# Second attention of a decoder layer: softmax along the keys' partition instead of along the free axis, on eight cores

## The chip, the cores and the metric

One Trainium2 chip; all eight cores run the same program, each on one batch element of the input. The metric is the device time in microseconds of the slowest core. TensorE is called PE, VectorE DVE, ScalarE ACT, GpSimd POOL, SyncE SP.

## The reference, cut to what matters

A decoder layer with pre-norm: self-attention with relative positions, cross-attention on a context of 120 rows, and a soft mixture of eight experts. The change touches the cross-attention. All is float32, `x` is (8, 256, 256), 16 heads of 16 features.

```python
def softmax_one(x, axis=-1):
    m = jnp.max(x, axis=axis, keepdims=True)
    e = jnp.exp(x - m)
    return e / (jnp.exp(-m) * 0 + 1.0 + jnp.sum(e, axis=axis, keepdims=True))
...
qh = (q @ Wq.T + bq)...; kh = (kv @ Wk.T + bk)...; vh = (kv @ Wv.T + bv)...   # kv: 120 rows
attn = softmax_one(jnp.einsum('bhqd,bhkd->bhqk', qh * scale, kh), axis=-1)
x = jnp.einsum('bhqk,bhkd->bhqd', attn, vh)
return x.transpose(0, 2, 1, 3).reshape(B, Nq, D) @ Wp.T + bp
```

## The kernel before

The layer of one batch element (256 tokens in two tiles of 128, `T = 2`; 256 features in two chunks, `C = 2`) is written out by hand as one instruction stream per engine, and semaphores tie the streams together. The order of the calls at the end of each engine's block is the schedule; nothing is reordered by a planner. SBUF and the eight PSUM banks are assigned by hand.

The first attention takes 16 steps `g` (`PAIRS`), two in a `unit_scores`: relative scores (three fp32r products each, L112 to L114) and content scores (L1224) on PE, `maximum` on DVE (L860), `exponentials` on ACT (L565), `inverse` on DVE (L867), `normalise` on POOL (L388), `transpose_prob` on PE (L1283), `copy_prob` on DVE or ACT (L878, L603), `contexts` on PE (L1312), `projection` (L1336), `residual` and the layer norm's statistics on DVE, `inverse_std` on POOL, `normed_t` (L1138) and `queries2` (L1365) on PE.

The second attention is steps 16 to 23: in each, 128 tokens by four heads by 120 keys. Tokens lie on the partitions. `scores(g)` (L1261) is one product of 480 columns on 64 rows, with keys spread by head (`keys_by_head` on POOL, ahead of time). Then per step `maximum` (128x480), the exponential of the negated maximum (L563) and `one_and_zero` on POOL (L394), four exponentials of 120 columns with an accumulated sum each (L565), `inverse` (L871, L873), `normalise` (L388), four transposes (L1286), a copy (L878 or L603). Two steps make a chunk of eight heads; `contexts(1, t, c)` multiplies value columns by the transposed probabilities, in four column groups of PE, and `copy_ctx`, `projection`, `residual` follow. The third layer norm (`statistics(2, t)`, `scales` on POOL L399, `routed` L890 to L896) leads to the router and the experts, which take about half of the time.

PE's clock has two levels; dummy products (`keep_warm`, L1130) stand where PE would idle behind the last projection. SP loads all weights; `b2` and the experts 2 to 4 are issued once the first attention's scores and contexts are done (L350 to L354).

Of the kernel before, what the change touches and what calls it, by code (L numbers as in the profile page):

```python
# [13 lines left out]
F32 = mybir.dt.float32  # L14
# [20 lines left out]
GH = 4  # L35
STEPS2 = T * H // GH
STEPS = PAIRS + STEPS2
LAG = 2
# [6 lines left out]
ACT_COPIES = (1, 2, 3, 11, 13, 15, 19, 22, 23)  # L45
# [13 lines left out]
    "cross_kv": (("xwk", C * D), ("xbk", C), ("xwv", C * D), ("xbv", D)),  # L59
# [67 lines left out]
def decoder_layer(nc, a, out):  # L127
# [3 lines left out]

    def pair_of_banks(i):
        return psum[:, i:i + 2, :].rearrange("p a n -> p (a n)")
# [22 lines left out]
    neg_max, exp_neg_max, sums, den, rsum = (keep.sb(n, [P, ROWS, GH]) for n in ("neg_max", "exp_neg_max", "sums", "den", "rsum"))  # L156
# [28 lines left out]
    prob_t2 = Memory(nc, keep.at + 4 * unit).sb("prob_t2", [SK, H, S])  # L185
# [14 lines left out]
    xbq, xbk, xbv, xbp = (part[n] for n in ("xbq", "xbk", "xbv", "xbp"))  # L200
    xbq_scaled = second.sb("xbqs", [P, C])
    con, kt2 = second.sb("con", [P, C, SK]), second.sb("kt2", [P, C, SK])
    k_by_head, vz2 = second.sb("k_by_head", [P, C, QUAD, SK]), second.sb("vz2", [SK, 2, D])
# [26 lines left out]
    def w2_of(e):  # L230
# [9 lines left out]
    k_spread, stored, zeros_set = sems("k_spread stored zeros_set")  # L240
    consts_set, vz_clear, vz2_clear = sems("consts_set vz_clear vz2_clear")
# [5 lines left out]
    s_psum, max_ready, exp_neg_ready, one_ready, exp_ready, rsum_ready, norm_ready, norm_ready_act, pt_psum, pt_ready, pt_ready_act = sems(  # L247
        "s_psum max_ready exp_neg_ready one_ready exp_ready rsum_ready norm_ready norm_ready_act pt_psum pt_ready pt_ready_act")
# [11 lines left out]
    def tile(m):  # L260

        per_tile = STEPS2 // T
        return m // per_tile, m // (HC // GH) % C, m % (HC // GH)
# [17 lines left out]
    def swapped_banks(t):  # L281

        return bank[2 * t].rearrange("p (a c n b i) -> p c n a b i", a=2, c=C, b=2, i=QB)

    def score_bank(g):

        return bank[(0, 1, 6, 7)[g % 4] if g < PAIRS else (1, 6, 7, 0)[g % 4]]

    def prob_places(g):

        from_ = bank[2 + g % 2]
        if g < PAIRS:
            t, u, a = g // (PAIRS // T), g // 2 % (UNITS // T), g % 2
            return (prob_t[:, t].rearrange("p k h (u s a i) -> p u a (k h) s i", s=2, a=2, i=QB)[:, u, a], from_.rearrange("p (x s i) -> p x s i", s=2, i=QB))
        t, c, q = tile(g - PAIRS)
        h = c * HC + q * GH
        return prob_t2[:, h:h + GH, t * P:(t + 1) * P], from_[0:SK, :].rearrange("p (h i) -> p h i", h=GH)

    def query_bank(t, o):

        return bank[(5, 0)[o]][:, :P] if t == 0 else bank[5][:, o * P:(o + 1) * P]

    def context_bank(layer, t, c=0):

        return bank[1 - c if (layer, t) == (1, T - 1) else 4].rearrange("p (c n) -> p c n", c=C)

    def slot_bank(j):

        return bank[(4, 5, 1, 6)[j]]
# [13 lines left out]
    with ctx, nc.Block() as block:  # L323
# [41 lines left out]
        def _(pool):  # L365
# [15 lines left out]
            def normalise(g):  # L381

                pool.wait_ge(rsum_ready, g + 1)
                groups, size = (2, S) if g < PAIRS else (GH, SK)

                own = slice(GH // 2 if g == STEPS - 1 else 0, groups)
                rows = prob[:, g % ROWS, :groups * size].rearrange("p (s j) -> p s j", s=groups)[:, own]
                nc.gpsimd.tensor_tensor(rows, rows, along(rsum[:, g % ROWS, own], "p (s a) -> p s a", (P, own.stop - own.start, size), a=1),  # L388
                                        ALU.mult).then_inc(norm_ready, 1)
# [16 lines left out]
            def keys_by_head(h):  # L406

                if h == 0:
                    pool.wait_ge(k2_ready, 1)
                shape = (P, C, SK)  # L410
                nc.gpsimd.tensor_tensor(k_by_head[:, :, h], kt2[:], along(quad_mask[:, h:h + 1], "p (a b) -> p a b", shape, a=1), ALU.mult).then_inc(k_spread, 1)

            nc.gpsimd.memset(vz[:], 0.0).then_inc(vz_clear, 1)
            nc.gpsimd.memset(vz2[:], 0.0).then_inc(vz2_clear, 1)
# [24 lines left out]
            mask_queries(1, 3)  # L439
            normalise(0)  # L440
            normalise(1)
            normalise(2)
            normalise(3)
            pool.wait_ge(out_in, DMA)
            add_bias(bo, 0, 0)
            add_bias(bo, 0, 1)
            normalise(4)
            keys_by_head(0)
            keys_by_head(1)
            normalise(5)  # L450
            keys_by_head(2)
            keys_by_head(3)
            normalise(6)
            normalise(7)
            slot_roots(0)
            normalise(8)
            normalise(9)
            slot_roots(1)
            normalise(10)
            normalise(11)  # L460
            normalise(12)
            normalise(13)
            normalise(14)
            inverse_std(1, 0)
            normalise(15)
            pool.wait_ge(xq_in, DMA)
            add_bias(xbp, 1, 0)
            one_and_zero(16)
            inverse_std(1, 1)
            normalise(16)  # L470
            one_and_zero(17)
            add_bias(xbp, 1, 1)
            normalise(17)
            one_and_zero(18)
            normalise(18)
            one_and_zero(19)
            normalise(19)
            one_and_zero(20)
            normalise(20)
            one_and_zero(21)  # L480
            normalise(21)
            one_and_zero(22)
            normalise(22)
            one_and_zero(23)
            normalise(23)
# [19 lines left out]
        def _(act):  # L505
            for t in range(T):
                act.wait_ge(xt_psum, t + 1)
                nc.scalar.copy(xt[:, :, t * P:(t + 1) * P], bank[2 * t][:, :D].rearrange("p (c n) -> p c n", c=C)).then_inc(xt_ready, 1)

            def queries_t(t):  # L510

                act.wait_ge(qt_psum, t + 1)
                for b in range(2):
                    m = nc.scalar.copy(qt[:, :, t * PAIRS:(t + 1) * PAIRS].rearrange("p c (n b) i -> p c n b i", b=2)[:, :, :, b],
                                       bank[2 * t].rearrange("p (a c n b i) -> p a c n b i", a=2, c=C, b=2, i=QB)[:, b, :, :, b])
                m.then_inc(qt_ready, 1)
# [25 lines left out]
            for c in range(C):  # L542
                m = nc.scalar.activation(kt[:, c, :], bank[2][:, c * S:(c + 1) * S], ACT.Identity, bias=bk_scaled[:, c:c + 1], scale=SCALE)
# [4 lines left out]
            def context_keys():  # L548

                act.wait_ge(k2_psum, 1)  # L550
                for c in range(C):
                    m = nc.scalar.activation(kt2[:, c, :], bank[4][:, c * SK:(c + 1) * SK], ACT.Identity, bias=xbk[:, c:c + 1])
                m.then_inc(k2_ready, 1)

            def exponentials(g):
# [5 lines left out]
                groups, size = (2, S) if g < PAIRS else (GH, SK)  # L561
                if g >= PAIRS:
                    nc.scalar.activation(exp_neg_max[:, r, :], neg_max[:, r, :], ACT.Exp).then_inc(exp_neg_ready, 1)  # L563
                for s in range(groups):
                    m = nc.scalar.activation(prob[:, r, s * size:(s + 1) * size], score_bank(g)[:, s * size:(s + 1) * size], ACT.Exp,  # L565
# [3 lines left out]
            def copy_ctx():  # L569

                act.wait_ge(ctx_psum, 1)
                nc.scalar.copy(ctx_t[:, :, :P], context_bank(0, 0)[:, :, :P]).then_inc(ctx_ready, 1)

            def copy_last_ctx(c):
                act.wait_ge(ctx_psum, 2 * T + c)

                act.wait_ge(out_psum, T)
                cols = slice((T - 1) * P, T * P)
                nc.scalar.copy(ctx_t[:, c, cols], context_bank(1, T - 1, c)[:, c, cols]).then_inc(ctx_ready, 1)

            def queries2():

                act.wait_ge(bias_scaled, 2)
                for c in range(C):
                    act.wait_ge(q2_psum, c + 1)
                    nc.scalar.activation(qt2[:, c, :P], query_bank(0, c), ACT.Identity, bias=xbq_scaled[:, c:c + 1], scale=SCALE).then_inc(q2_ready, 1)

            def split_xn3(t):
# [3 lines left out]
                act.wait_ge(ctx_psum, 2 * T - 1 + C)  # L592
# [36 lines left out]
            def normalise_last():  # L629

                act.wait_ge(rsum_ready, STEPS)
                r = (STEPS - 1) % ROWS
                for s in range(GH // 2):
                    rows = prob[:, r, s * SK:(s + 1) * SK]
                    m = nc.scalar.activation(rows, rows, ACT.Copy, scale=rsum[:, r, s:s + 1])
                m.then_inc(norm_ready_act, 1)

            queries_t(1)
            act.wait_ge(qt_ready, T)
            queries_by_head(0)  # L640
            queries_by_position(1, 0)
            queries_by_head(1)
            queries_by_position(1, 1)
# [989 lines left out]
```

## Time and profile before

| | |
|---|---|
| median of 3 runs | 172.03 us (171.74 to 172.68) |
| the profiled execution: time, span of its slowest core | 170.88 us, 169.1 us |
| spans of the eight cores | 166.6 to 169.1 us |
| PE, PE weight loads | 92%, 79% of the span |
| ACT, DVE, POOL | 65%, 58%, 50% |
| HBM read | 22.51 MB |

Busy shares are of the slowest core's span. A matmul's duration includes its way through the array, so neighbouring matmuls overlap; how fast PE issues is read from groups in the chain ("x4" in 0.44 us). A float32 product is two issues. Weight loads have rows of their own (PEld) and overlap with products.

### The profile page before, as it was taken

The page shows a single profiled execution, that of the slowest core. Times are in us where ns is not written, and L with a number is a line of the kernel's source. Part 1 is how long each engine was busy: PE and PEld are TensorE (multiplying, and loading weights), DVE is VectorE, ACT ScalarE, POOL GpSimd, SP SyncE. Part 2 cuts the span into 40 slices and gives each one's busy share as a digit, 9 for nine tenths or more (in the row PEclk, how much of TensorE's full clock was granted, in tenths as well). Part 3 has the DMA queues.
Part 4 walks back from the last instruction along what each step waited for, and adds up shares of the span by engine and source line. Part 5 has one row for each costly group of instructions (what it writes and reads, how often), then busy time and mean ns, then how long its engine had stood idle before and what let it go on. Part 6 is the DMA issues. An engine that isn't in the chain of part 4 may idle for free.

```text
span 169.1 us, 4011 instructions; the slowest of 8 cores (166.6 to 169.1 us)
## 1 busy us (share of the span) xinstructions
PE 155.2 (92%) x1552; PEld 134.0 (79%) x1552; DVE 98.3 (58%) x225; ACT 109.6 (65%) x340; POOL 85.1 (50%) x76
## 2 busy tenths in 40 slices
PE   7699899999999794958899899998999999999993
PEld 7579577777868654526489799998999999999992
DVE  2388976267488958574563886576451433614352
ACT  3186667998657549295313992799978578685700
POOL 4279345984825406466131002991469385583900
PEclk9999999999999998796999999999999999999999
DMA  5999999800000029999960000000299986000001
GB/s 76 238 295 291 319 307 311 268 12 0 4 0 4 2 35 335 257 284 280 334 224 0 0 4 0 4 0 0 102 275 313 307 273 227 0 0 4 0 0 62
DMA packets 13842, 23.02 MB, mean 136 GB/s; under 512 B 768, under 2 KB 10880, under 8 KB 13696
## 3 DMA queue, kind: packets, MB, share of 16 engines
q1 hardware_dynamic: 13824, 22.77, 44.5%
q8 instruction: 12, 0.20, 0.5%
q14 instruction: 6, 0.05, 0.1%
HBM read 22.51 MB, written 0.26 MB: 135 GB/s over the span
## 4 chain that ended last, share of the span: by engine, by line
PE 63%; DVE 12%; ACT 12%; DMA 3%; issue 3%; POOL 3%; DVEq 1%; SPq 1%
PE banks L1548 13%; PE banks L112 8%; PE banks L113 8%; PE banks L114 8%; PE banks L1224 6%; PE banks L1283 4%; PE banks L1312 3%; DMA queries<-in_queries 3%; PE banks L1286 2%; ACT col_prob L714 2%; PE banks L1261 2%; POOL prob L388 2%; DVE neg_max L860 2%; PE banks L1365 2%; ACT log L720 2%
## 5 line engine op out<-in xcount | busy, mean ns | idle before, releaser
L388 POOL TENSOR_TENSOR prob<-prob,rsum 128x512 f32<-128x512 f32 (+2 forms) x24 | 24.1, 1009 | 21.4 <-DVE rsum L867 14.7
L565 ACT ACTIVATE prob<-banks,neg_max 128x256 f32<-128x256 f32 (+1 forms) x64 | 26.2, 435 | 6.5 <-DVE neg_max L860 6.0
L499 POOL TENSOR_TENSOR w_split_lo<-early_w,w_split_hi 128x2048 fp32r<-128x2048 f32 x4 | 19.1, 4790 | 19.1 <-DVE w_split_hi L1072 13.9
L1078 DVE TENSOR_TENSOR hid_lo<-banks,hid_hi 128x512 fp32r<-128x512 f32 x16 | 11.1, 692 | 24.7 <-ACT hid_hi L774 24.7
L499 POOL TENSOR_TENSOR w_split_lo<-late_w,w_split_hi 128x2048 fp32r<-128x2048 f32 x4 | 18.3, 4582 | 13.2 <-ACT w_split_hi L779 13.2
L769 ACT ACTIVATE banks<-banks,lasting 128x128 f32<-128x128 f32 x64 | 17.9, 345 | 3.0 <-PE banks L1548 2.7
L112 PE MATMUL banks<-w_split_hi,hid_hi 128*128 128x256 f32 x64 | 18.7, 292 | 0.5 <-DVE hid_lo L1078 0.5
L114 PE MATMUL banks<-w_split_lo,hid_hi 128*128 128x256 f32 x64 | 18.1, 283 | 0.0
L113 PE MATMUL banks<-w_split_hi,hid_lo 128*128 128x256 f32 x64 | 18.1, 283 | 0.0
L860 DVE TENSOR_REDUCE neg_max<-banks 128x2 f32<-128x512 f32 (+1 forms) x24 | 15.6, 671 | 4.0 <-PE banks L1224 2.6
L1548 PE MATMUL banks<-inp,early_w 128*128 128x128 f32 x128 | 14.9, 275 | 0.0
L1548 PE MATMUL banks<-inp,late_w 128*128 128x128 f32 x128 | 14.9, 275 | 0.0
L1548 PEld LDWEIGHTS banks<-inp,late_w 128*128 128x128 f32 x128 | 14.6, 192 | 0.0
L1548 PEld LDWEIGHTS banks<-inp,early_w 128*128 128x128 f32 x128 | 14.6, 192 | 0.0
L565 ACT ACTIVATION_READ_ACCUMULATOR prob<-banks,neg_max 128x1 f32 x64 | 14.3, 223 | 0.0
L112 PEld LDWEIGHTS banks<-w_split_hi,hid_hi 128*128 128x128 f32 x64 | 12.3, 192 | 0.7 <-DVE hid_lo L1078 0.7
L113 PEld LDWEIGHTS banks<-w_split_hi,hid_lo 128*128 128x128 f32 x64 | 12.3, 192 | 0.0
L114 PEld LDWEIGHTS banks<-w_split_lo,hid_hi 128*128 128x128 f32 x64 | 12.2, 191 | 0.0
L1224 PE MATMUL banks<-kt,q_by_head 64*32 64x256 f32 x128 | 10.5, 388 | 0.6 <-DVE kt_swapped L850 0.6
L878 DVE COPY prob_t<-banks 128x512 f32<-128x512 f32 (+1 forms) x15 | 10.1, 682 | 0.8 <-PE banks L1286 0.4
L1224 PE MATMUL banks<-kt_swapped,q_by_head 64*32 64x256 f32 x128 | 10.5, 388 | 0.0
L112 PE MATMUL banks<-rel_hi,q_by_pos_hi 128*128 128x256 f32 x32 | 10.5, 328 | 0.0
(169 smaller groups left out, 394.2 us busy)
## 6 DMA issues: line engine op xcount, KB each, us to landing
early_w<-in_w SPq DMA_DIRECT2D x8, 1024.0 KB, 13.5
late_w<-in_w SPq DMA_DIRECT2D x8, 1024.0 KB, 14.6
slot_emb<-in_slot_embeds SPq DMA_DIRECT2D x1, 1024.0 KB, 14.2
b<-in_b SPq DMA_DIRECT2D x1, 1024.0 KB, 6.6
cross_kv<-in_cross_kv SPq DMA_DIRECT2D x1, 641.0 KB, 9.0
cross_q<-in_cross_q SPq DMA_DIRECT2D x1, 641.0 KB, 11.1
queries<-in_queries SPq DMA_DIRECT2D x1, 384.0 KB, 5.7
values<-in_values SPq DMA_DIRECT2D x1, 384.0 KB, 7.5
```

Of the source, the lines that this page charges most:

```text
L112: nc.tensor.matmul(out, a.hi, b.hi, start=start, stop=False)
L113: nc.tensor.matmul(out, a.lo, b.hi, start=False, stop=False)
L114: return nc.tensor.matmul(out, a.hi, b.lo, start=False, stop=stop)
L388: nc.gpsimd.tensor_tensor(rows, rows, along(rsum[:, g % ROWS, own], "p (s a) -> p s a", (P, own.stop - own.start, size), a=1), ALU.mult).t ...
L499: nc.gpsimd.tensor_tensor(part.lo[:], w2_of(e), part[:].hi_value(), ALU.subtract).then_inc(w2_lo, 1)
L565: m = nc.scalar.activation(prob[:, r, s * size:(s + 1) * size], score_bank(g)[:, s * size:(s + 1) * size], ACT.Exp, bias=neg_max[:, r, s:s ...
L769: m = nc.scalar.activation(hidden[:, k, :], hidden[:, k, :], ACT.Gelu, bias=b1[:, e, n * HK // 2 + k:n * HK // 2 + k + 1])
L860: nc.vector.tensor_reduce(neg_max[:, g % ROWS, :groups], score_bank(g)[:, :groups * size].rearrange("p (s j) -> p s j", s=groups), AX.X, A ...
L878: nc.vector.tensor_copy(to, transposed).then_inc(pt_ready, 1)
L1078: nc.vector.tensor_tensor(part.lo, hidden_bank(e, n), part.hi_value(), ALU.subtract).then_inc(h_lo, 1)
L1224: m = nc.tensor.matmul(score_bank(g)[rows, s * S:(s + 1) * S], q_by_head[features, chunk, n].rearrange("p h i -> p (h i)"), keys[features, ...
L1548: m = nc.tensor.matmul(bank[4 + (2 * e + n) % 4][:, k % 4 * P:(k % 4 + 1) * P], w1_of(e)[:, c, k * P:(k + 1) * P], inp[:, c, e * SLOTS:(e ...
```

## The change

The second attention is computed key by key. Per token tile `t` and chunk `c` (eight heads):
- `cross_scores`: scores by token, four products of 32 rows and 240 columns, only for the maximum; `cross_maximum` reduces 960 columns on DVE, `split_maximum` writes the maxima as a high and a low part into a tile, `transpose_max` turns it, and `max_rows_act` or `max_rows_dve` spreads it over the heads.
- `scores_by_key`: the scores again, keys on the partitions, 512 columns in each of two banks, from queries masked by head (`queries_spread`, one half on DVE, one on POOL); `subtract_max` adds the negated maximum with one more product per bank (fp32r).
- `cross_exponentials`: one ACT instruction over 1024 columns, straight to `prob_t2`; no sums, no transposes, no copies.
- Two rows are added to the keys (`KEYS = 122`): the maxima and the constants 1 and 0 are made so that the denominator is a 17th column of the context (`v_and_one`). `cross_contexts`: per head one product with 128 tokens as weights and 17 columns; `cross_normalise` divides on DVE; `turn_contexts` transposes back for the projection.

The first attention's order changes as well: banks 2, 3, 0, 1 for scores and 6, 7 for transposes, the context's keys and values and the first projection earlier, both first slot transposes together, the second half of the contexts behind the first cross scores. The third layer norm's centring (`centred`) is taken out of `routed`. The `cross_kv` pack grows by 129 columns.

```diff
-            def one_and_zero(g):
-
-                pool.wait_ge(exp_neg_ready, g - PAIRS + 1)
-                nc.gpsimd.tensor_scalar(den[:, g % ROWS, :], exp_neg_max[:, g % ROWS, :], 0.0, 1.0, ALU.mult, ALU.add).then_inc(one_ready, 1)
...
+            def queries_spread(t, c):
+                if t == 0:
+                    pool.wait_ge(q2_ready, C)
+                else:
+                    pool.wait_ge(q2_ready_dve, C)
+                    pool.wait_ge(lifted_psum, c + 1)
+                nc.gpsimd.tensor_tensor(*spread_queries(t, c), ALU.mult).then_inc(q_masked2[t * C + c], 1)
...
+            def max_rows_act(t, c):
+                act.wait_ge(rows_psum, t * C + c + 1)
+                for h in range(QUAD):
+                    m = nc.scalar.activation(max_rows[:, c, h, :], bank[4][:, :P], ACT.Copy, scale=pick[:, h:h + 1])
+                m.then_inc(rows_ready[t * C + c], 1)
...
+            def cross_exponentials(t, c):
+                k = t * C + c
+                act.wait_ge(lifted_psum, k + 1)
+                nc.scalar.activation(prob_t2[:, c * HC:(c + 1) * HC, t * P:(t + 1) * P],
+                                     pair_of_banks(lifted_banks(k))[0:KEYS, :].rearrange("p (h n) -> p h n", n=P), ACT.Exp).then_inc(exp2_ready, 1)
...
+            queries2(0)
+            copy_prob(15)
+            max_rows_act(0, 0)
+            cross_exponentials(0, 0)
+            cross_exponentials(0, 1)
+            copy_turned()
+            max_rows_act(1, 0)
+            cross_exponentials(1, 0)
+            cross_exponentials(1, 1)
+            copy_last_turned(0)
+            copy_last_turned(1)
...
+            def centred(t):
+                nc.vector.scalar_tensor_tensor(xl[:, t, :], X[:, t, :], mean_var[:, 2, t, 0:1], gamma, ALU.subtract, ALU.mult).then_inc(xl_ready, 1)
...
-                nc.vector.scalar_tensor_tensor(xn3[:, t, :], xl[:, t, :], inv[:, t:t + 1], gamma, ALU.mult, ALU.mult).then_inc(xn3_ready, 1)
+                nc.vector.tensor_scalar(xn3[:, t, :], xl[:, t, :], powers[:, t, 0:1], inv[:, t:t + 1], ALU.mult, ALU.mult).then_inc(xn3_ready, 1)
...
+            def cross_maximum(t, c):
+                dve.wait_ge(s2_psum, (t + 1) * C)
+                nc.vector.tensor_reduce(neg_max2[:, t * C + c], cross_score_banks(c).rearrange("p q (s j) -> p q s j", s=2), AX.X, ALU.max, negate=True).then_inc(max2_ready, 1)
...
+            queries_spread(0, 1)
+            cross_maximum(0, 0)
+            copy_ctx()
+            split_maximum(0, 0)
+            cross_maximum(0, 1)
+            split_maximum(0, 1)
             residual(0, 1)
             statistics(1, 1)
+            max_rows_dve(0, 1)
             layer_norm(xn2, 1, 1).then_inc(xn_ready, 1)
             copy_xt2(1)
             queries2()
+            queries_spread(1, 0)
+            cross_normalise(0, slice(0, H))
+            cross_maximum(1, 0)
+            split_maximum(1, 0)
+            cross_maximum(1, 1)
+            split_maximum(1, 1)
             residual(1, 0)
+            max_rows_dve(1, 1)
             statistics(2, 0)
+            centred(0)
             routed(0)
+            cross_normalise(1, slice(0, HC))
+            cross_normalise(1, slice(HC, H))
             residual(1, 1)
...
+            def cross_contexts(t, c):
+                k = t * C + c
+                pe.wait_ge(exp2_ready, k + 1)
...
+                for h in range(c * HC, (c + 1) * HC):
+                    m = nc.tensor.matmul(cross_context_bank(t, c)[:, h, 0:HD + 1], prob_t2[:, h, t * P:(t + 1) * P], v_and_one[:, h, :], start=True, stop=True)
+                m.then_inc(ctx2_psum, 1)
...
+            transpose_prob(14)
+            transpose_prob(15)
+            cross_scores(0, 0)
+            cross_scores(0, 1)
+            contexts(1, 0, 1, 2)
+            contexts(1, 1, 1, 2)
+            scores_by_key(0, 0)
+            transpose_max(0, 0)
             projection(0, 1)
+            subtract_max(0, 0)
+            transpose_max(0, 1)
+            scores_by_key(0, 1)
+            subtract_max(0, 1)
             normed_t(1)
+            cross_contexts(0, 0)
             queries2(1)
+            cross_contexts(0, 1)
+            cross_scores(1, 0)
+            cross_scores(1, 1)
+            turn_contexts(0)
+            scores_by_key(1, 0)
+            transpose_max(1, 0)
             projection(1, 0)
+            subtract_max(1, 0)
+            transpose_max(1, 1)
+            scores_by_key(1, 1)
+            subtract_max(1, 1)
+            cross_contexts(1, 0)
+            cross_contexts(1, 1)
+            turn_contexts(1, range(0, 1))
+            turn_contexts(1, range(1, 2))
             projection(1, 1, (0,))
             projection(1, 1, (1,))
```

## Rows read from the trace of the kernel before

**Rows 1.** The page: busy us (share) xinstructions of each engine.
```profile
PE 155.2 (92%) x1552; PEld 134.0 (79%) x1552; DVE 98.3 (58%) x225; ACT 109.6 (65%) x340; POOL 85.1 (50%) x76
```

**Rows 2.** Cores: span and mean granted PE clock.
```profile
core 1: 169.1 us, clock 0.980
...
core 7: 166.6 us, clock 0.999
```

**Rows 3.** Stages, core 1 three, core 7 last: length, engines' busy us, clock, DMA.
```profile
66.00:70.00 4.00, 3.87 (x18) 3.22 (x20) 2.84 (x9) 2.15 (x13) 2.42 (x6) 0.59 0.92 284
...
73.00:77.00 4.00, 1.36 (x9) 0.88 (x10) 2.46 (x8) 4.00 (x25) 2.29 (x4) 0.99 0.92 288
77.00:81.00 4.00, 4.00 (x29) 2.79 (x28) 1.70 (x6) 2.08 (x9) 1.73 (x3) 0.58 0.94 290
...
72.00:76.00 4.00, 1.41 (x16) 1.00 (x20) 2.28 (x10) 4.00 (x24) 2.35 (x5) 1.00 1.06 304
```

**Rows 4.** Score products, projections by line: core 7, then core 1 (ns; first, last start).
```profile
L1261 PE MATMUL banks<-k_by_head,qt x16: 562/615/667, 59.6 to 70.2; 64*128 64x480 f32 x16
...
L1336 PE MATMUL banks<-cross_q,ctx_t x8: 377/379/483, 77.5 to 81.8; 128*128 128x256 f32 x8
...
L1261 PE MATMUL banks<-k_by_head,qt x16: 562/615/1082, 60.4 to 71.8; 64*128 64x480 f32 x16
...
L1336 PE MATMUL banks<-cross_q,ctx_t x8: 377/418/634, 79.7 to 84.3; 128*128 128x256 f32 x8
```

**Rows 5.** Chain at the first attention's end, core 1: start, us, what.
```profile
50.40 0.12 PE banks L114
...
51.22 0.68 DVE neg_max L860
...
56.53 0.44 PE banks L1138 x2
```

**Rows 6.** PE: chain, timeline and weight loads, core 1 (mean ns of one).
```profile
57.40 0.44 PE banks L1283 x4
...
59.41 1.03 PE banks L1312 x64
...
60.38 1.07 PE L1261 MATMUL banks<-k_by_head,qt 64*128 64x480 f32 x4
...
L1150 PEld LDWEIGHTS banks<-values,xt 128*128 128x128 f32 x8 | 1.4, 190 | 0.2
L1312 PEld LDWEIGHTS banks<-prob_t,vz 128*32 128x32 f32 x192 | 3.6, 110 | 0.7 <-issue 0.6
```

**Rows 7.** DVE, ACT, POOL groups by form, and Gelu in the chain, core 1.
```profile
L860 DVE TENSOR_REDUCE neg_max<-banks 128x4 f32<-128x480 f32 x8 | 5.1, 647 | 1.3 <-PE banks L1261 1.3
L816 DVE TENSOR_TENSOR q_masked<-q_tok,consts 128x512 f32<-128x512 f32 x2 | 3.2, 1646 | 0.1
L1057 DVE TENSOR_REDUCE row_max<-banks 128x1 f32<-128x1024 f32 x2 | 2.3, 1216 | 0.0
...
L565 ACT ACTIVATE prob<-banks,neg_max 128x120 f32<-128x120 f32 x32 | 11.3, 395 | 0.0
L736 ACT ACTIVATE row_exp<-banks,row_max 128x1024 f32<-128x1024 f32 x2 | 2.2, 1122 | 4.2 <-DVE row_max L1057 4.2
...
111.44 1.12 ACT banks L769 x4
...
L388 POOL TENSOR_TENSOR prob<-prob,rsum 128x480 f32<-128x480 f32 x7 | 7.0, 997 | 5.3 <-DVE rsum L873 5.3
```

**Rows 8.** SP's issue of b2 (timeline), and the out pack's landing (us).
```profile
60.57 0.34 SPq L352 DMA_DIRECT2D b<-in_b  x1
...
out<-in_out SPq DMA_DIRECT2D x1, 384.0 KB, 9.4
```

**Rows 9.** Chain behind the last projection, core 1.
```profile
86.76 0.71 POOL powers L399
...
87.71 0.32 DVE xl L891
```

More of the change, by code:

```diff
@@ L560, in exponentials @@
                     act.wait_ge(pt_psum, g - ROWS + 1)
[L561 to L565, printed above, removed]
+                for s in range(2):
+                    m = nc.scalar.activation(prob[:, r, s * S:(s + 1) * S], score_bank(g)[:, s * S:(s + 1) * S], ACT.Exp,
                                              bias=neg_max[:, r, s:s + 1], accum_out=sums[:, r, s:s + 1])
@@ L974, in _ @@
             invert_slots()
+            inverse(8)
+            inverse(9)
             inverse(10)
             inverse(11)
-            split_slots(1)
+            residual(0, 0)
+            statistics(1, 0)
             maximum(12)
@@ new lines, in subtract_max @@
+            def subtract_max(t, c):
+                k = t * C + c
+                if k == 0:
+                    pe.wait_ge(spread_ready, 1)
+                pe.wait_ge(rows_ready[k], 1)
+                for b in range(2):
+                    rows = slice(b * P // 2, (b + 1) * P // 2)
+                    m = nc.tensor.matmul(bank[lifted_banks(k) + b][0:KEYS, :], spread[rows, :], max_rows[rows, c].rearrange("p h n -> p (h n)"), start=False, stop=True,
+                                         tile_position=(rows.start, 0))
+                m.then_inc(lifted_psum, 1)
@@ L1300, in contexts @@
+                for s in range(2):
+                    for t in range(T):
+                        m = nc.tensor.transpose(to[:, t, s, :, :], prob[:, g % ROWS, s * S + t * P:s * S + (t + 1) * P], ident)
+                m.then_inc(pt_psum, 1)
+            def contexts(t, c, part=0, parts=1):
+                if t == 0:
+                    pe.wait_ge(slot_lo, 1)
+                copied_probs(PAIRS // T * t + PAIRS // T // parts * (part + 1))
                 size = P // parts
                 cols = slice(t * P + part * size, t * P + (part + 1) * size)
-                key_tiles = T if layer == 0 else 1
@@ L1303, in contexts @@
                 for par in range(2):
[L1304 removed]
+                    for k in range(T):
                         for q in range(4):
                             rows, h = slice(q * 2 * HD, (q + 1) * 2 * HD), c * HC + 2 * q + par
[L1307 to L1313 removed]
@@ L1314, in contexts @@
-                if (c == C - 1 or (layer, t) == (1, T - 1)) and part == parts - 1:
-                    m.then_inc(ctx_psum, 1)
+                            m = nc.tensor.matmul(context_bank[rows, c, cols], vz[:, k, par, c * P + rows.start:c * P + rows.stop],
+                                                 prob_t[:, t, k, h, part * size:(part + 1) * size], start=(par == 0 and k == 0), stop=(par == 1 and k == T - 1),
+                                                 tile_position=(0, q * 2 * HD))
```

548 lines of the change are left out of this document (258 added, 290 removed).

## The prediction, on record before the kernel ran

> **What bounds the kernel now.** I read the page's busy shares first: TensorE (PE) is busy 92% of the span [rows 1], so a stage where it isn't busy is where time can be had. Next the cores: all run one kernel, yet the span goes from 166.6 us (core 7, clock 0.999) to 169.1 (core 1, 0.980) [rows 2]. The table of stages shows where: in the second attention, from about 60 to 84 us. On core 1 the granted clock averages 0.59 in 66 to 70 us and 0.58 in 77 to 81, a mix of its two levels, 2.4 and 1.2 GHz; ahead of the second fall, in 73 to 77, PE was busy for 1.36 us of 4. Core 7 was nearly as idle, 1.41 of 4, and kept the full clock [rows 3]. From the first score product to the last output projection the stage takes 22.2 us on core 7 (59.6 to 81.8) and 23.9 on core 1 (60.4 to 84.3) [rows 4]. So the two falls cost 1.7 us together. What the order of work costs by itself is 22.2. The work through the stage hops between engines: maximum, exponentials with accumulator reads, reciprocal, POOL's multiplication (about 1 us each), transpose, copy, context. At the end of the first attention the chain leaves PE for DVE (51.22 to 56.53 us), and comes back for the query product [rows 5].
>
> **What the change removes.** For eight steps: eight normalisations on POOL (1.0 us each), 32 transposes at 0.11 (four in 0.44; 3.5 us of PE issue), eight score products in four pairs, 0.8 us of issue a pair (3.2), and contexts in 64 issues, under twice the 1.03 us that 64 issues of half the columns took in the first attention, 1.9: 8.6 us of PE. ACT loses 32 exponentials of 120 columns with their accumulator reads (busy 11.3 us), three copies and the last normalisation. DVE loses eight maxima of 0.65, eight pairs of sum and reciprocal and five copies [rows 6, 7].
>
> **What it adds, priced by the nearest rows.** Scores twice. By token: four heads' row groups at once, 240 columns; a pair of 480-column products in two row groups has a busy time of 1.07 for two products of 0.8, so they ran together, and I take 0.4 each, 0.85 for two [rows 6]. By key: two 512-column products together, 0.85. Subtraction of the maximum: 512 columns of fp32r at the 0.12 per 256 of the relative scores, 0.22 [rows 5]. Maximum on DVE over 960 columns: 0.65 for 480 and 1.22 for 1024, so 1.15; its split into two small operations with a drain, 0.35. Rows of maxima: on ACT four activations of 128 columns, 0.28 apart as in the Gelu rows, 1.15; on DVE one 512-column operation, 0.68. Exponentials: 1.12 for 1024 columns, without the read. Masked queries: 512 columns, 1.0 on POOL as its normalisations; on DVE 0.65 as a maximum of 480, but 1.65 in the one group of this very kind (a product of two SBUF tiles with broadcasts, beside POOL's). I take 1.65 and keep both for the range [rows 6, 7].
>
> The disputed price is the new context: per quarter eight products with 128 tokens as weights and 17 columns streamed, so 16 weight loads. What is an upper bound? Loads of 128 columns take 190 ns and loads of 32 columns 110, so 0.83 ns a column above a fixed part, 107 ns for 128; and no group with 128-column weights issues faster than 0.11 us (transposes, 128-column products). Lower bound: 32-column loads in four column groups issue 0.0165 apart, 0.066 for 128 columns. So 16 issues cost 1.05 to 1.75 us; I take 1.75, the row with the same weight width [rows 6]. The Trainium skill (TensorE: Matmul & The Clock Gate, section LDWEIGHTS) says the load time is the number of weight columns over 1.2 per ns, whatever the contraction depth, 107 ns here. By that rule a quarter costs 1.7, by the low row 1.05; the rule speaks against the change, since 17 columns then cost as much as 128, and the trace's slope of 0.83 agrees with it. PE's new work is then 1.7 + 3.4 + 0.9 + 7.0 + 0.9 (eight single transposes) = 13.9 us against 8.6: PE does more, ACT and POOL less.
>
> **The sum, on core 1's axis.** *First attention.* PE issues back to back until unit 7's scores end at 51.2 and DVE takes over [rows 5]. The first projection (0.87) and one more transpose (0.44) now lie ahead of that: 52.5. In exchange layer norm and query product no longer wait for DVE's chain. PE has 5.2 us left (five transposed steps and two of slots at 0.44, the normed transpose 0.22, half the contexts 1.03, queries 0.9): 57.7. ACT is later: exponentials 14 from 53.5, 15 until 55.3, both slot roundings (0.85 each) 57.0, copy 57.5, bias and queries 58.35. First cross scores 58.4, against 60.4: 2.0 earlier. The contexts' second half (1.03), ahead of the scores before, now stands behind them.
> The parameter pack for the context grows by 129 columns, 66 KB, and POOL waits for the pack behind it two normalisations sooner; both land while PE still makes the first relative scores, so I cost them at nothing, and at 66 KB's own time, some 0.2 us, if that cover is gone. The late weights are released by the first attention's last context (b2's issue at 60.57; after, that context ends near 60.4 too): unmoved [rows 8].
> *First tile.* The products take 0.85, and with 0.27 for the array and a hop DVE could begin at 59.6; but it is at its masked queries until 58.4 + 1.65 = 60.05. Maximum (+1.15) 61.2, copy of the first attention's contexts and split (+0.65) 61.85. PE transposes the maxima, with hops 62.25; ACT spreads them (+1.15) 63.4; subtraction and hop, and the exponentials start at 63.95. In DVE's queue stand, meanwhile: second maximum and split (+1.5) 63.3, first attention's last residual and its statistics (+1.3) 64.65, the second rows (+0.65) 65.3, the layer norm 65.65. So the second subtraction ends at 65.55 and its exponentials at 66.95; the normed transpose at 65.95. Now PE is what lasts: first contexts (+1.75) 67.7, queries of the second tile (+0.9) 68.6, second contexts (+1.75) 70.35, score products (+0.85) 71.2.
> *Second tile.* DVE's masked queries run 69.2 to 70.85, then it normalises the first tile's contexts (+0.7) 71.55; maximum and split (+1.5) 73.05; transpose and hops 73.4; ACT's rows (+1.15) 74.6. Behind the second maximum and split (74.55) DVE has the residual (75.0) and the rows, 75.9, so the last subtraction ends at 76.2. Contexts then fill PE from 76.2 to 79.7 (2 x 1.75), and the last exponentials (until 77.55) are hidden behind the first of them. Array and hop 79.95, normalisation (+0.65) 80.6, one transpose 80.95, ACT's copy (+0.3) 81.25, and with its weight load the last product starts at about 81.6. Before it started at 84.3 [rows 4]: 2.7 us earlier.
> *Tail.* The third norm's centring (0.32) leaves the chain: it now lies beside POOL's power (0.71): 0.3 more [rows 9]. If DVE were not free there, it would cost its 0.3 again. Everything behind (router, experts) is unchanged and moves along.
> Together 3.0 us at full clock. That is against core 1's trace, which has two falls in it; so the plan itself is worth only 3.0 - 1.7 = 1.3, the rest is fewer falls. In my schedule PE issues 2.1 of 3.1 us in its thinnest long stretch (73.1 to 76.2), where before it was busy for 1.36 of 4 [rows 3]. I take half of the 1.7 for the slowest of eight cores, 0.85: **2.15 us**. The profiled execution took 170.88 with its span of 169.1; the median of the runs is 172.03. The median lies 1.15 above the profiled execution, and I put the gain on the median: 169.9 (168.7 for a profiled one).
>
> **Rivals.**
> 1. *The clock falls as often as before.* For: new hops of PE to ACT or DVE and back, four per tile. Against: 13.9 us of issue instead of 8.6. Gain 3.0 - 1.7 = 1.3: 170.7. Chance 0.18.
> 2. *Wide loads are cheap.* At 1.05 us a quarter three of the four lie on the chain: 3 x 0.7 = 2.1 more: 167.8. For: the low row. Against: no 128-column load so fast. Chance 0.12.
> 3. *The reordered first attention gives nothing.* ACT's queue there is tight (slots, copy, queries); any wait of a transpose on a copy goes through. The 2.0 us are lost, gain 0.15: 171.9. Chance 0.15.
> 4. *Slower: TensorE at 1.2 GHz in its long groups.* Some 10 us of PE issue lie on the chain (contexts 5.3, queries, scores, projection); each us run at half costs one more, while before the falls hit transposes and waits partly hidden. The point is 3.0 us of such issue. At 5 us: 172.03 - 3.0 + 5 = 174.0. For: core 1's two falls have a mean near 0.6 over 4 us each [rows 3]. Against: the denser stretch. Chance 0.12.
> The forecast has 0.43 with its own range of 168.4 to 171.4.
>
> **How the numbers follow.** A change under 0.5% (0.86 us) can't be told from none here. Faster: forecast 0.38, rival 1 0.14, rival 2 0.12, rival 3 0.04: 0.68. Same: 0.05 + 0.04 + 0.08: 0.17. Slower: rival 4, part of 3: 0.15. The range of 167.2 to 172.6 takes in the low load price and a lost reordering with a fall, and leaves out rival 4 and the far end of rival 2.
>
> **What would show it.** Right: cross scores near 58.4; context groups of 16 issues taking 1.75 us with loads near 190 ns; the 960-column maximum at 1.15; the last projection near 81.6; ACT and POOL shares down, PE's up in 60 to 82 us; centring beside POOL's power. Wrong: context groups near 1.05; first cross scores still at 60; clock under 0.9 over more than 3 us of contexts; DVE's masked queries as the last wait ahead of the maxima in both tiles. What would make the number wrong above all is if small hops that I priced at 0.05 to 0.1 are larger, as there are some twenty of them.

## The result, and the profile after

The change made the kernel half a per cent slower: 173.5 us (median of 20 runs), against 172.6 for the kernel before (20 runs beside them). The ratio is 1.0049, with a 95% interval of 1.0026 to 1.0072. The forecast was faster, 169.9 us, and its range ended at 172.6. The profiled execution took 174.1 us. In some executions the cores of one die run at a lower clock, whatever the kernel: the ratios and the medians of the experiments leave these out, and in the third set, where cores 4 to 7 read 0.95 or less in every execution, only cores 0 to 3 are compared.

The page's busy line answers [rows 1]. TensorE (PE) is busy for 7.6 us more, ACT for 7.8 and POOL for 6.9 less, the directions that I had given (PE's rise holds its longer durations at the lower clock too):

```profile
PE 162.8 (94%) x1568; PEld 140.6 (82%) x1568; DVE 96.4 (56%) x216; ACT 101.8 (59%) x276; POOL 78.2 (45%) x63
```

The cores answer [rows 2]. Where the slowest had 0.980, five of eight now have 0.970 or less:

```profile
core 1: 172.3 us, clock 0.958
core 2: 167.4 us, clock 0.988
core 3: 170.7 us, clock 0.967
...
core 7: 170.2 us, clock 0.968
```

Core 2 kept the full clock until 81.4 us, so it shows the new plan undisturbed. Its PE timeline (start, us, engine, line, shapes; "x16" are instructions, two for each fp32 product):

```profile
58.09 1.09 PE L1310 MATMUL banks<-k_by_parity,qt 32*128 32x240 f32 x16
...
65.62 1.86 PE L1398 MATMUL banks<-v_and_one,prob_t 122*128 122x17 f32 x16
67.33 1.14 PE L1460 MATMUL banks<-xt,cross_q 128*128 128x128 f32 x8
...
71.48 1.12 PE L1338 MATMUL banks<-q_spread,kt 64*122 64x512 f32 x4
...
76.45 3.75 PE L1398 MATMUL banks<-v_and_one,prob_t 122*128 122x17 f32 x32
80.04 0.31 PE L1412 MATMUL banks<-consts,ctx_tok 128*128 128x128 f32 x1
...
80.99 1.74 PE L1431 MATMUL banks<-cross_q,ctx_t 128*128 128x256 f32 x4
```

That is nearly the forecast's own timetable: first cross scores at 58.1 (58.4 forecast), the first quarter of the contexts in 1.71 (1.75), the last two quarters from 76.45 to 80.04 (76.2 to 79.7). The slowest core, core 1, has the same work from its cross scores on, but at another clock:

```profile
68.28 1.86 PE L1398 MATMUL banks<-v_and_one,prob_t 122*128 122x17 f32 x16
69.98 1.14 PE L1460 MATMUL banks<-xt,cross_q 128*128 128x128 f32 x8
70.96 1.92 PE L1398 MATMUL banks<-v_and_one,prob_t 122*128 122x17 f32 x16
72.81 1.98 PE L1310 MATMUL banks<-k_by_parity,qt 32*128 32x240 f32 x16
...
75.33 2.07 PE L1338 MATMUL banks<-q_spread,kt 64*122 64x512 f32 x4
...
77.60 1.91 PE L1431 MATMUL banks<-cross_q,ctx_t 128*128 128x256 f32 x4
...
85.96 1.74 PE L1431 MATMUL banks<-cross_q,ctx_t 128*128 128x256 f32 x4
```

Behind the contexts each group takes nearly double: score products 1.98 for 1.09, products by key 2.07 for 1.12, the projection 1.91 for 1.03. What did PE do ahead of such a fall? Core 7's stages, in the columns of [rows 3] (PE and PEld busy come first, the clock after POOL):

```profile
66.00:70.00 4.00, 4.00 (x38) 4.00 (x37) 1.77 (x4) 0.90 (x1) 1.08 (x2) 1.00 0.91 267
...
70.00:74.00 4.00, 4.00 (x26) 2.56 (x27) 2.06 (x5) 0.37 (x1) 0.94 (x1) 0.58 1.00 284
80.00:84.00 4.00, 3.55 (x20) 3.29 (x20) 1.32 (x5) 0.37 (x2) 0.00 (x0) 0.61 1.03 347
84.00:88.00 4.00, 4.00 (x18) 3.48 (x18) 2.07 (x7) 0.84 (x3) 1.20 (x2) 0.54 0.83 291
```

From 66 to 70 both rows, matmuls and weight loads, are busy for all 4.00 us, and at 70.6 the clock falls to 1.2 GHz. Most of this work is context products: 128 columns of weights loaded, 17 streamed. In the kernel before, the falls came after stretches in which PE mostly waited: 1.36 busy of 4 us [rows 3], and 1.52 of the 3.70 us ahead of core 1's first fall, at 66.7. So a new theory (Theory A): the contexts, though they fill PE, are what the clock falls behind.

A full stretch was not always followed by a fall. Cores 0, 2 and 5 kept their clock there until 81.4 to 82.3 us. Core 0:

```profile
66.00:70.00 4.00, 4.00 (x38) 4.00 (x38) 1.70 (x4) 0.96 (x1) 1.07 (x2) 1.00 1.00 348
70.00:74.00 4.00, 3.70 (x32) 2.34 (x32) 2.91 (x7) 0.55 (x2) 1.02 (x1) 1.00 1.03 292
```

What decides between the cores no run shows. Ahead of the later falls, at 80.9 to 86.3, PE was busy for 3.0 to 3.5 of 3.5 us.

### The profile page after: what moved, and what is told of

It is laid out like the page before. It is cut to its first block, busy times and chain, and to the rows that moved or that the text cites. A ratio compares the mean times of both kernels' runs of the same rounds, so it can differ in the third digit from the quotient of the medians.

```text
span 172.3 us, 3940 instructions; the slowest of 8 cores (167.4 to 172.3 us)
## 1 busy us (share of the span) xinstructions
PE 162.8 (94%) x1568; PEld 140.6 (82%) x1568; DVE 96.4 (56%) x216; ACT 101.8 (59%) x276; POOL 78.2 (45%) x63
## 4 chain that ended last, share of the span: by engine, by line
PE 71%; ACT 11%; DVE 9%; DMA 3%; issue 3%; SPq 1%; DVEq 0%
PE banks L1640 12%; PE banks L111 8%; PE banks L112 8%; PE banks L113 8%; PE banks L1269 6%; PE banks L1367 4%; PE banks L1398 4%; DMA queries<-in_queries 3%; PE banks L1175 3%; PE banks L1431 3%; ACT col_prob L730 2%; PE banks L1338 2%; PE banks L1195 2%; PE banks L1382 2%; DVE w_split_hi L1117 1%
## 5 line engine op out<-in xcount | busy, mean ns | idle before, releaser
L401 POOL TENSOR_TENSOR prob<-prob,rsum 128x512 f32<-128x512 f32 x16 | 16.3, 1040 | 11.8 <-DVE rsum L878 11.7
L785 ACT ACTIVATE banks<-banks,lasting 128x128 f32<-128x128 f32 x64 | 17.8, 345 | 3.0 <-PE banks L1640 2.7
L577 ACT ACTIVATE prob<-banks,neg_max 128x256 f32<-128x256 f32 x32 | 14.7, 476 | 6.4 <-DVE neg_max L874 6.4
L874 DVE TENSOR_REDUCE neg_max<-banks 128x2 f32<-128x512 f32 x16 | 10.4, 686 | 5.8 <-PE banks L1269 5.7
L1269 PE MATMUL banks<-kt,q_by_head 64*32 64x256 f32 x128 | 11.1, 388 | 0.0
L1367 PEld LDWEIGHTS banks<-consts,prob 128*128 128x128 f32 x64 | 6.9, 141 | 4.2 <-issue 2.9
L1175 PE MATMUL banks<-zeros 128*128 128x128 f32 x56 | 9.3, 337 | 1.1 <-DVE zeros L814 1.1
```

Of the source, the lines that this page charges most:

```text
L577: m = nc.scalar.activation(prob[:, r, s * S:(s + 1) * S], score_bank(g)[:, s * S:(s + 1) * S], ACT.Exp, bias=neg_max[:, r, s:s + 1], accum ...
L785: m = nc.scalar.activation(hidden[:, k, :], hidden[:, k, :], ACT.Gelu, bias=b1[:, e, n * HK // 2 + k:n * HK // 2 + k + 1])
L1175: nc.tensor.matmul(to[:, :P], zeros[:], zeros[:], start=True, stop=True)
L1269: m = nc.tensor.matmul(score_bank(g)[rows, s * S:(s + 1) * S], q_by_head[features, chunk, n].rearrange("p h i -> p (h i)"), keys[features, ...
L1367: m = nc.tensor.transpose(to[:, t, s, :, :], prob[:, g % ROWS, s * S + t * P:s * S + (t + 1) * P], ident)
```

## The experiments

Each ran in five rounds with the kernel before on the same chip; ratios are to it. Chips differ by some tenths of a per cent, so kernels of one set are compared first.

**First set.** The control is the kernel after, unchanged.

> The changed kernel as it is, on this chip, as the measure for the others. In its first runs the slowest core's granted clock was 0.957 to 0.970 and the spans of cores at equal clock agree: 166.3 us at 1.00, 167.8 at 0.988, 168.9 at 0.978, 170.4 at 0.968, 171.8 at 0.958, so each fall of the clock costs some 1.35 us. Theory A (the extra time is extra falls, and they come behind the 17-column contexts) and theory B (falls, but from PE's waits for DVE and ACT) both expect 0 to 1.3 us above the kernel before, with two falls a core on average. Theory C (the new order of work is itself slower, the clock aside) expects spans above those of the kernel before at equal clock.

Measured: 173.6 us (before 172.6), ratio 1.005 (0.9993 to 1.0107). Over its runs the clock of a core and its span go together: 15 cores with a mean clock of 0.99 have a median span of 167.7 us, 22 with 0.97 have 170.4. One hundredth of clock costs 1.35 us.

*Contexts four and seven heads wide.* The same loads in the same order, but each product streams several heads' values; what it writes beyond its own 17 columns is overwritten by the products behind it.

```
-m = matmul(cross_context_bank(t, c)[:, h, 0:HD + 1],
-           prob_t2[:, h, t * P:(t + 1) * P], v_and_one[:, h, :])
+to = min(h + 7, H)        # ctx_wide4: h + 4
+m = matmul(cross_context_bank(t, c)[:, h:to, 0:HD + 1],
+           prob_t2[:, h, t * P:(t + 1) * P], v_and_one[:, h:to, :])
```

> Each context product streams the value columns of four heads (68 columns) instead of one (17); the three neighbours' columns are overwritten by their own products, so the outputs stay. Issue should stay bound by the weight load, 0.107 us. Theory A: about half of the falls go, 1 to 1.5 us below the changed kernel. Theory B: the same time and falls within 0.3 us.

> As the one before with seven heads, 119 columns, 0.10 us of streaming under a load of 0.107 us: the context group of 16 issues stays at 1.70 to 1.85 us. Theory A: falls behind the contexts vanish, the slowest core keeps one fall or none, 2.0 to 3.5 us below the changed kernel and 1 to 2.5 us below the kernel before. Theory B and C: within 0.3 us of the changed kernel, or up to 0.3 us slower from the columns streamed.

Measured: four heads 170.4 us, ratio 0.9853 (0.9816 to 0.989); seven heads 169.8, ratio 0.9825 (0.9792 to 0.9858). Streaming up to seven times the columns made the kernel 3.9 us faster than the control, four times 3.2: both more than Theory A had expected (2.0 to 3.5 and 1 to 1.5), and theories B and C expected nothing. With four heads three cores still fall at 81 to 82 us. Core 7 of the seven-wide kernel, in 4 us stretches:

```profile
70.00:74.00 4.00, 3.67 (x28) 1.91 (x27) 3.42 (x7) 1.22 (x5) 0.35 (x1) 1.00 1.02 304
80.00:84.00 4.00, 3.53 (x26) 2.98 (x26) 2.06 (x8) 1.21 (x4) 0.90 (x2) 1.00 0.99 341
```

Its context loads (ns: least, median, most; first and last start), and its PE timeline:

```profile
L1399 PEld LDWEIGHTS banks<-v_and_one,prob_t x64: 186/192/192, 65.4 to 79.8; 122*128 122x128 f32 x64
```

```profile
65.49 1.94 PE L1399 MATMUL banks<-v_and_one,prob_t 122*128 122x119 f32 x16
67.27 1.06 PE L1461 MATMUL banks<-xt,cross_q 128*128 128x128 f32 x8
...
76.33 3.75 PE L1399 MATMUL banks<-v_and_one,prob_t 122*128 122x119 f32 x32
79.92 0.31 PE L1413 MATMUL banks<-consts,ctx_tok 128*128 128x128 f32 x1
```

The clock is 1.00 in both stretches; no core of this execution has a fall in the second attention. The two last quarters take 3.59 us from first start to the next group (76.33 to 79.92), exactly as with 17 columns (76.45 to 80.04): the streamed columns are free, and the loads, the same in both, are what is left to set the pace.

*The kernel before, kept awake.* Products of zeros, which nothing reads, in two of its waits:

```
+pe.wait_ge(exp_ready, 21)
+keep_warm(5, bank[1])
 transpose_prob(20)
+keep_warm(4, bank[1])
 transpose_prob(21)
```

> The kernel before with nine dummy products in the place where PE waits for POOL's normalisations of steps 20 and 21 (72.5 to 76.8 us), about 2 us of issue in some 3.4 us of idleness. If the fall behind that place costs what the spread of the cores says (1.5 us), the kernel before becomes 1 to 1.5 us faster and its cores read a clock above 0.988; if the dummies delay the transposes instead, it is 0 to 0.5 us slower. Theory C has no view of it.

Measured: 170.3 us, ratio 0.9858 (0.9823 to 0.9894), a gain of 2.3 us where 1 to 1.5 was expected. The old plan too was losing more than 2 us to the clock; what the change made worse was there already.

**Second set**, on another chip (before: 172.3 us).

*Seven-wide contexts in the first tile alone* (`to = min(h + (7 if t == 0 else 1), H)`).

> The kernel after with seven-wide context products for the first tile alone; the second tile's stay 17 columns wide. Theory A (a fall comes behind each run of 17-column products): the falls near 70 us go, those at 80 to 86 us stay, one per core on most cores: mean clock about 0.985, median 171.0 to 172.0, ratio to the kernel before 0.990 to 0.996. Rival E (only the first tile's group matters, as the clock then holds by itself): as the seven-wide kernel, 169.8. Rival F (only the second tile's matters): as the kernel after, 173.4 or more.

Measured: 172.4 us, ratio 1.0023 (0.9993 to 1.0052). The falls near 70 us are gone and those at 79.5 to 83.5 stay, on seven of eight cores, as Theory A said. Core 0 of this kernel:

```profile
70.00:74.00 4.00, 3.54 (x27) 1.77 (x27) 3.41 (x8) 1.36 (x5) 0.21 (x1) 1.00 1.00 299
80.00:84.00 4.00, 3.55 (x13) 2.78 (x13) 1.15 (x4) 0.92 (x4) 0.00 (x0) 0.50 0.99 344
```

The time is above the expected 0.990 to 0.996, in part because this chip's other kernels lie higher too (next). Against the next kernel, wide in both tiles, it is 2.3 us slower (the centring, the other difference of the two, is worth less than 0.1).

*Centring put back behind the root*, with seven-wide contexts:

```
-scalar_tensor_tensor(xl, X, mean, gamma, subtract, mult)   # ahead of the root
+tensor_scalar(xl, X, mean, root, subtract, mult)           # behind the root
```

> The kernel after with its contexts seven heads wide and the centring put back where it was: subtraction and scale behind the root, gamma last. My price of this edit was 0.3 us at the second tile. If it holds: 169.8 + 0.3 = 170.1, ratio to the seven-wide kernel 1.002. Rival: the tail waits for the root and not for VectorE, so nothing: 169.8.

Measured: 170.1 us, ratio 0.9897 (0.9846 to 0.9948), too wide for 0.3 us. The traces tell it. VectorE's last residual and last normalisation, core 7 of the first set's seven-wide kernel with early centring, and core 1 with it put back:

```profile
82.19 0.42 DVE L889 TENSOR_TENSOR x_res<-banks,x_res 128x256 f32<-128x256 f32 x1 [1.55 <-PE banks L1432]
...
84.71 0.21 DVE L899 TENSOR_SCALAR clamped<-powers 128x1 f32<-128x1 f32 x1 [0.26 <-POOL powers L406]
...
85.23 0.41 DVE L904 TENSOR_SCALAR xn<-xl,powers,inv 128x256 f32<-128x256 f32 x1
```

```profile
82.44 0.42 DVE L889 TENSOR_TENSOR x_res<-banks,x_res 128x256 f32<-128x256 f32 x1 [1.55 <-PE banks L1433]
...
84.77 0.21 DVE L899 TENSOR_SCALAR clamped<-powers 128x1 f32<-128x1 f32 x1 [0.51 <-POOL powers L406]
84.90 0.40 DVE L900 TENSOR_SCALAR xl<-x_res,mean_var,powers 128x256 f32<-128x256 f32 x1
85.22 0.16 DVE L902 RECIPROCAL inv<-clamped 128x1 f32<-128x1 f32 x1
85.48 0.48 DVE L905 SCALAR_TENSOR_TENSOR xn<-xl,inv,lasting 128x256 f32<-128x256 f32 x1
```

From residual to the end of the norm: 3.45 us against 3.52. Moving the centring is worth 0.07, not 0.3. Put back, it lies between the clamp and the reciprocal, and the reciprocal starts 0.45 behind the clamp (85.22) instead of 0.25 (84.96): 0.2 lost. But ahead of the clamp stands POOL's power, first with early centring, then with it put back:

```profile
83.80 0.88 POOL L406 TENSOR_TENSOR powers<-moments,exponents 128x2 f32<-128x2 f32 x1
```

```profile
84.03 0.70 POOL L406 TENSOR_TENSOR powers<-moments,exponents 128x2 f32<-128x2 f32 x1
```

Beside VectorE's early centring the power takes 0.88 us instead of 0.70, on all eight cores of both, so that the early centring pays back 0.2 there; why POOL is slower beside it no run shows.

*Zeros at the start*, in PE's waits for the first transfers, in both plans (three calls of two or three products, 10 in all).

> The kernel after with its contexts seven heads wide, and unread products of zeros in TensorE's early gaps: two behind each of the first two transposes, three more ahead of the wait for the query weights, three ahead of the wait for the queries by token. Theory A (each stretch at 1.2 GHz costs the slowest core about 1.35 us, and those left in the wide kernel are all at 7.8 to 9.4 us or at 19 us): the early ones go, most cores read 0.99 to 1.00, the median falls from 169.8 by about 0.8 to 1.3, less what the products delay (0 to 0.5): 168.5 to 169.4, ratio to the kernel before 0.975 to 0.980. Rival D (an early stretch at 1.2 GHz costs nothing, since TensorE waits for transfers there): 169.7 or more.

> The kernel before with unread products of zeros ahead of probability rows 20 and 21 and the same early products as in the wide kernel of this call. With the clock full in both, the difference between the two is what the change of plan itself is worth. My reading of the traces (first cross scores 1.5 us earlier, the stage itself 1.2 longer, tail 0.35 shorter) says 0.3 to 0.6 us for the new plan: this kernel at 169.1 to 170.0. The rival, my forecast's 1.3 us at full clock: the two stand 1.3 us or more apart.

Measured: 170.5 us (0.9896, 0.986 to 0.9932) and 170.5 us (0.9924, 0.9884 to 0.9964), both slower than expected. All 88 cores of the seven-wide kernel's runs now read 0.996 or more, yet it is no faster than its neighbour with the old tail (170.1), and its median core, 167.2 us, is later than that kernel's cores at full clock (166.6): the ten products cost 0.6. As a remedy they gave nothing. What the early falls cost stays open. With the old tail, the cores at 0.99 are 1.3 us later (167.95 against 166.6). But of the profiled ones core 3, which falls at 8.4 us, waited 1.15 us for the queries' transfer before that (first products at 8.73, against 6.54 on core 2, the fastest), so much of the 1.3 is the transfer's. And the pair does not compare the plans at full clock, as meant: five cores of the old plan still fall at 66 to 67 us.

**Third set.** Two versions of the old plan with 17 products of zeros in its three waits, which differ only in the columns that they stream:

```
 scores(19)
+keep_warm(8, bank[3])    # before_narrow: the same product with 17 columns
 normed_t(1)
 ...
+keep_warm(5, bank[1])    # and 4, ahead of rows 20 and 21, as above
```

> The kernel before, with unread 128-column products of zeros in its three waits of the second attention: eight ahead of the second tile's normed transpose, five and four ahead of the transposes of probability rows 20 and 21. It keeps the old plan and the full clock from about 20 us on. If the new plan is worth nothing at full clock (in the traces so far 68.2 us from the first relative scores by head to the transpose of the third norm in both), it equals the seven-wide kernel of this call within 0.3 us: 169.8 on a chip like the first. If my forecast's 1.3 us is right, the seven-wide kernel is 1.3 us faster than this one.

> The same seventeen products in the same places, with the same 128-column loads of weights, but each streams 17 columns. Theory A (what keeps the clock is what TensorE streams, so products of 17 columns behind full loads count like a wait): the clock falls as in the kernel before, 172 to 173 us, ratio 0.997 to 1.003. Rival (TensorE's being busy with loads keeps the clock): as the 128-column version, 169.8 to 170.3, ratio 0.986.

> The seven-wide kernel once more, for comparison on this chip with the full-clock version of the old plan: 169.8 (ratio 0.9825) as on the first chip. Against before_full: equal within 0.3 us if the plan is worth nothing at full clock, 1.3 us lower if the forecast's price of the plan holds.

Measured on cores 0 to 3, median over the runs of the slowest of the four: kernel before 170.3 us, 128 columns 167.5, 17 columns 169.3, seven-wide 168.1. The new plan is not the faster one here, as the forecast's 1.3 us would have it. Core 0 with 128 columns, then with 17:

```profile
63.00:66.00 3.00, 2.60 (x22) 2.31 (x21) 2.63 (x10) 3.00 (x20) 1.94 (x4) 1.00 1.01 310
66.00:70.00 4.00, 3.45 (x38) 2.19 (x36) 3.34 (x9) 1.75 (x11) 2.73 (x5) 1.00 0.95 258
70.00:74.00 4.00, 3.56 (x28) 2.46 (x25) 3.04 (x9) 3.79 (x24) 2.29 (x4) 1.00 1.00 294
74.00:78.00 4.00, 3.27 (x37) 2.65 (x37) 2.75 (x9) 2.68 (x16) 2.29 (x4) 1.00 1.02 310
```

```profile
63.00:66.00 3.00, 2.60 (x23) 2.32 (x22) 2.63 (x10) 3.00 (x19) 1.95 (x4) 1.00 0.75 239
66.00:70.00 4.00, 3.45 (x38) 2.19 (x36) 3.34 (x9) 1.72 (x11) 2.72 (x5) 1.00 0.97 304
70.00:74.00 4.00, 3.47 (x28) 2.46 (x25) 3.03 (x9) 3.80 (x24) 2.29 (x4) 1.00 0.98 288
74.00:78.00 4.00, 3.98 (x34) 3.12 (x34) 2.31 (x7) 2.64 (x15) 2.29 (x4) 0.60 0.98 279
```

Up to 74 us PE and PEld are busy alike in every stretch (2.60 and 2.60, 3.45 and 3.45, 3.56 and 3.47; loads 2.46 and 2.46). Then one keeps its clock, the other falls to a mean of 0.60. Five of eight cores of the narrow version have a fall between 60 and 80 us, none of the wide one. That settles the cause: nothing but the columns streamed differs between the two. The narrow products still gave back 1.0 of the 2.8 us, which I had not expected.

*The 128-column version once more, on another chip.*

> The old plan with 128-column products of zeros in its three waits, once more, for its ratio to the kernel before on a chip with both dies undisturbed. If the two plans are worth the same at full clock: ratio 0.981 to 0.987, as the seven-wide kernel's 0.9825 on its chip. If the forecast's 1.3 us holds for the new plan: 0.989 or more.

Measured: 170.6 us (before 171.8), ratio 0.9921 (0.9886 to 0.9956). That is above what I expected from equal plans and in the region that I had given to the forecast's 1.3 us. The cores speak against that reading: 55 of them at full clock have a median span of 167.1 us, against 166.8, 166.7 and 166.6 for the seven-wide kernels' (34, 24 and 24 cores, three chips). Cores at full clock of one and the same chip, old plan and new, read 166.7 and 166.75 (first set), 167.6 and 167.2 (second, zeros at the start), 166.9 and 166.7 (third). So at full clock the new plan is worth between nothing and 0.5 us. The rest of the difference would then be in how far the slowest of eight lies above the median core, which changes with the chip.

## Why the prediction was wrong, step by step

The miss is 3.6 us: 173.5 measured, 169.9 forecast. It has three parts. The kernel before read 172.6 beside it rather than 172.0 (0.6). The plan at full clock gained about nothing instead of 1.3. The rest is the clock: by this reckoning it cost 0.9 more than before instead of giving back 0.85 (1.75 together).

**The clock.** The failed step is "in my schedule PE issues 2.1 of 3.1 us in its thinnest long stretch", against 1.36 of 4 before, and so fewer falls. I counted PE's issue time, and took 0.85 us of the 1.7 back on the strength of it. The first falls came behind the fullest stretches, with both rows at 4.00 of 4, as these were filled with products that stream 17 columns behind 128 columns of weights; in place of 0.85 us won, seven-wide contexts in the same plan are 3.9 us faster. The Trainium skill (Perfetto Trace Analysis, Identifying the Most-Contended Engine) warns that matmul busy time is a bad measure of how close TensorE is to its limit. The trace agrees: behind a row that reads 4.00 of 4 with 17 columns there was room for 119 in the same 3.59 us. PEld's 4.00 of 4 told no more about the clock. Rival 4, TensorE at 1.2 GHz in its long groups, had the right sign and place, and I gave it 0.12 because of "the denser stretch", the same wrong measure. That its 174.0 is so near is in part luck: it set 5 us of clock against a plan 3.0 faster, and the runs show 3.9 against the seven-wide 169.8. Rival 1 kept the clock as before and put the time at 170.7; the falls rose instead.

**The plan at full clock.** Take two cores without a fall: core 1 of the full-clock old plan and core 7 of the seven-wide kernel. First relative scores, first cross scores, last projection (its last product starts 0.32 into the row of the old plan, 0.83 into the new), then the transpose of the third norm:

```profile
17.64 0.37 PE L1224 MATMUL banks<-kt,q_by_head 64*32 64x256 f32 x1 [0.61 <-DVE kt_swapped L850]
...
59.29 1.08 PE L1261 MATMUL banks<-k_by_head,qt 64*128 64x480 f32 x4
...
81.10 0.70 PE L1336 MATMUL banks<-cross_q,ctx_t 128*128 128x256 f32 x2 [0.37 <-ACT ctx_t L579]
...
85.83 0.44 PE L1138 MATMUL banks<-consts,xn 128*128 128x128 f32 x2 [0.21 <-DVE xn L896]
```

```profile
17.50 0.37 PE L1269 MATMUL banks<-kt,q_by_head 64*32 64x256 f32 x1 [0.63 <-DVE kt_swapped L865]
...
57.96 1.09 PE L1310 MATMUL banks<-k_by_parity,qt 32*128 32x240 f32 x16
...
80.88 1.21 PE L1432 MATMUL banks<-cross_q,ctx_t 128*128 128x256 f32 x4
...
85.70 0.44 PE L1183 MATMUL banks<-consts,xn 128*128 128x128 f32 x2
```

- *First attention, "2.0 earlier"*: 41.65 us from first relative to first cross scores before, 40.46 after: 1.2, so rival 3, which had nothing here, is out. I had timed core 1; from its own first relative scores my 58.4 asked for 39.7. Row 15's exponentials, the head of ACT's queue, ended 37.5 behind them and not 36.6; the queue behind (two slot roundings 1.6, copy, bias, queries) was sized rightly.
- *Second attention*: cross scores to last projection 22.1 before; I asked for 23.2, and it takes 23.75. Up to the second tile's scores the timetable holds within 0.1. Then the last contexts start 18.4 behind the cross scores, not 17.8. PE takes its queue in order, and the transpose of the second maxima stood behind the subtraction that waits for ACT's rows (0.37 idle). A subtraction is also two products, one for each bank, and takes 0.44 (75.89 to 76.33): I had priced one, 0.22, so my sum for PE is 0.9 short, of which 0.2 lies on the chain here.
- *Contexts*: priced at 1.75 us a quarter, measured 1.71 to 1.80, with loads of 192 ns. Rival 2's 1.05 is out. The Trainium skill (TensorE: Matmul & The Clock Gate, section LDWEIGHTS) sets the load by its columns alone, 107 ns by its formula; 16 issues in 1.71 to 1.80 are 107 to 112 ns each, and the trace agrees.
- *Tail*: 0.07 by the centring instead of 0.3: I had it hidden beside POOL's power at no cost, and it lengthened the power by 0.18. The last projection to the transposed norm takes 3.99 for 4.41 before all the same. The other 0.35 fits a wait of 0.44 that the old plan's trace shows behind the last statistics, with no releaser; I had not seen it, and its cause stays open.
- *Late weights, masked queries, maxima*: b2's issue at 60.34 on core 2 for 60.57 [rows 8]; masked queries on VectorE 1.12 beside POOL's and 0.69 alone, where I took 1.65; the 960-column maximum 1.15, as priced.

Together, from first relative scores to the third norm's transpose, 68.19 us before and 68.20 after. What was won in the first attention (1.2) and the tail (0.4) is spent in the second attention (1.6).

## What to carry to other kernels

When a change swaps long products for many short ones behind full weight loads, price the clock as well as the issue time: look at what the products stream, not only at how busy the row is. Where loads set the pace, wider products may cost nothing and keep the clock; here two lines turned 1.005 into 0.9825 on one chip. And compare plans on a core without falls, from a common event in the same trace: my core 1 mixed two falls and a late start into the base.

## What the runs showed of the hardware

- Products with 119 columns and with 17, behind 128-column loads, issue at the same pace: 32 of either in 3.59 us.
- Two kernels have the same products, loads and busy shares up to 74 us, but 17 of the products stream 128 columns in one and 17 columns in the other: core 0 kept 2.4 GHz with the first and fell to 1.2 with the second (third set).
- POOL's power of 128x2 takes 0.88 us with a VectorE operation of 256 columns beside it and 0.70 without, on every core of two executions.
- A hundredth less of mean clock costs a core 1.35 us, and the kernel's time is the slowest of eight: the kernel before, with a mean clock of 0.98 over its cores, gains 1.4% when it is kept awake.
- At full clock a core's span still varies from 166 to 169.5 us, at least in part by when its first transfers land. In one execution of the seven-wide kernel with zeros at the start, core 6 (168.6 us) first reads its relative parameters at 9.02 us, when their transfer has landed, and core 5 (166.4) at 7.98; more zeros don't help that.
